# A Fourier layer on one core: stage A's banks and waits in another order, and a halving pass on GpSimd that waits for TensorE instead of VectorE

## The chip, the cores and the metric

One core of one Trainium2 chip runs the whole program. The metric is the device time of one execution in microseconds. The engines are TensorE (PE in the profile, its weight loads PEld), VectorE (DVE), ScalarE (ACT), GpSimd (POOL) and the queue that issues the DMAs (SP).

## The reference

The input x is 4 images of 128 x 128 pixels with 768 channels, in 8 blocks of 96. Cut to what matters:

```python
xf = jnp.fft.rfft2(x.astype(jnp.float32), axes=(1, 2), norm='ortho')
xf = xf.reshape(B, H, W // 2 + 1, NUM_BLOCKS, BLOCK)
xr, xi = (xf.real, xf.imag)
o1r = relu(einsum(xr, w1[0]) - einsum(xi, w1[1]) + b1[0])
o1i = relu(einsum(xi, w1[0]) + einsum(xr, w1[1]) + b1[1])
o2r = einsum(o1r, w2[0]) - einsum(o1i, w2[1]) + b2[0]
o2i = einsum(o1i, w2[0]) + einsum(o1r, w2[1]) + b2[1]
o = softshrink(stack([o2r, o2i]), 0.01)
out = jnp.fft.irfft2(complex(o), s=(H, W), axes=(1, 2), norm='ortho') + x
```

The einsums multiply each block's 96 channels by that block's own 96 x 96 matrices.

## The kernel before, in words

The work is cut into 32 units, one for each image and block of channels, numbered `n`. Two buffers `xs[0]` and `xs[1]` hold the x of an even and of an odd unit; the loops unroll four units. Fourier transforms are matmuls with constant matrices. Each engine has its program written out by hand, in a fixed order, and semaphores alone tie the engines together. One unit goes through these stages:

- **Stage A** (`stage_a`, L749 to L774): the transform along one axis, straight from `xs`, in NA = 24 groups `at` of 4 rows; each group fills one PSUM bank, given by `bank_a`. A group is 4 matmuls in the program and 8 in the trace, since TensorE takes an fp32 matmul in two passes. ScalarE (L508, L509) and VectorE (L646, L647) copy the banks into `spectrum`, mostly in turn. `a_done` counts the groups that TensorE has finished.
- **The first gather**: the layers work on groups `s` of frequencies. For `s = 0` both engines gather from `spectrum` into `whole[0]` and `halved[0]`: VectorE in three parts, the last of which (L661 into `whole`, L662 and L663 into `halved`) comes after all copies of stage A; ScalarE adds L487. L661 raises `early_gathered`, L663 raises `first_halved`.
- **Layers** (stages B, C, D): B is the first matmul (L787 from `whole`, L799 from `halved`), VectorE copies its banks into `mixed` (L669), C is L816, ScalarE and VectorE apply the relu, D is L839 and L849. TensorE waits ahead of its first B matmul for `early_gathered` (L784) and for ScalarE's `whole_gathered`. VectorE also undoes the fold of the previous unit's x here (`unfold_step`, L605 to L611), step by step between its copies.
- **Stages E and F** (`inverse`): the transforms back, in NQ = 24 chunks `q`. E (L866) fills banks 4 to 6 in turn, ScalarE copies the high part (L546), VectorE the low part (L710, raises `low_copied`); F (L876 to L878) adds three products into banks 0, 1 and 7 in turn, and VectorE adds the bank to x (`add`, L700 and L704, raises `f_added`). TensorE issues E of two chunks, then F of the two chunks before them. The last two chunks' F come later (`late`), into banks 2 and 3.

TensorE's order around a unit's end is: layers of `n`; groups 0 and 1 (AHEAD = 2) of stage A of `n + 1`, into banks 2 and 3; E and F of `n`; groups 2 to 23 of stage A of `n + 1`; `late`. Groups 2 to 5 go into banks that E and F have used, so each waits for VectorE to have read that bank; from group 6 on each waits for the group four before it. In VectorE's order the last of `inverse` is: L710 of chunk 22, L710 of chunk 23, `add` of chunk 20, `add` of chunk 21. The 21st `f_added` of a unit is that of chunk 20.

GpSimd folds each x that arrives (`fold`) and, ahead of that, multiplies a third of the columns of the *current* unit's x by 0.5 in place (`halve`, L458: one instruction over 96 x 32 elements a partition). It may do so only after stage A has read that x. Its result is next needed by VectorE's first `add` of the same unit (`x_halved`), after the layers.

Of the kernel before, what the change touches and what calls it, by code (L numbers as in the profile page):

```python
# [43 lines left out]
NA = TILE_ROWS // A_ROWS  # L44
CHUNK = 4
NQ = BLOCK // CHUNK
# [19 lines left out]
def group_rows(t, b):  # L66

    if t < NP:
        return [12 * t + 3 * i + b for i in range(A_ROWS)]
    return [j if j < TILE_ROWS else MIDDLE for j in (12 * t + 3 * i + 3 - b for i in range(A_ROWS))]  # L70
# [89 lines left out]
def fourier_mlp(nc, x, w1, b1, w2, b2, dft, out):  # L160
    with ExitStack() as ctx:
# [3 lines left out]
        def sem(name):  # L165
            return ctx.enter_context(nc.semaphore(name))
# [50 lines left out]
        def bank(i, p=SIZE, n=512):  # L217
            return psum[0:p, i, 0:n]
# [5 lines left out]
        AHEAD = 2  # L224

        def bank_a(at):

            return bank(2 + at if at < AHEAD else (4, 7, 5, 6)[(at - AHEAD) % 4])

        def banks_b(s):  # L230

# [60 lines left out]
        early_gathered, first_halved = sem("early_gathered"), sem("first_halved")  # L292
        whole_gathered, halved_gathered = sem("whole_gathered"), sem("halved_gathered")
        a_done, act_copied, dve_copied = sem("a_done"), sem("act_copied"), sem("dve_copied")
# [5 lines left out]
        e_done, high_copied, low_copied = sem("e_done"), sem("high_copied"), sem("low_copied")  # L300
# [19 lines left out]
        def mirrored(t, lo, hi):  # L320

            return t[:, TILE_ROWS - hi:TILE_ROWS - lo + 1, :][:, ::-1, :]
# [102 lines left out]
        @block.gpsimd  # L425
        def _(pool):
            def fold(m, par):

                t = xs[par]
                steps = (m * 2 + par - 1) * (2 * NFOLD)  # L430
                for i in range(NFOLD):
                    lo, hi = max(i * FOLD_ROWS, 1), i * FOLD_ROWS + (FOLD_ROWS - 1)
                    if i % 2 == 0:
                        pool.wait_ge(x_loaded[par][i // 2], (m + 1) * (16 * TRANSFERS[i // 2]))
                    up, down, twice = t[:, lo:hi + 1, :], mirrored(t, lo, hi), doubled[:, 0:hi + 1 - lo]
                    if i > 0:
                        pool.wait_ge(x_folded[par], m * NFOLD + i)
                    else:

                        ends, odd, twice_odd = t[:, 0:MIDDLE + 1:MIDDLE, 0:BLOCK], t[:, MIDDLE, BLOCK:], doubled[:, FOLD_ROWS - 1, BLOCK:]  # L440
                        pool.tensor_tensor(ends, ends, ends, ALU.add)
                        pool.tensor_tensor(twice_odd, odd, odd, ALU.add)
                        pool.tensor_tensor(t[:, 0, BLOCK:], t[:, 0, BLOCK:], odd, ALU.add)
                    pool.tensor_tensor(twice, down, down, ALU.add).then_inc(pool_steps, 1)
                    pool.tensor_tensor(up, up, down, ALU.add).then_inc(pool_steps, 1)  # L445

                    pool.wait_ge(pool_steps, steps + 2 * (i + 1))
                    if i == 0:
                        pool.tensor_tensor(odd, t[:, 0, BLOCK:], twice_odd, ALU.subtract)
                    pool.tensor_tensor(down, up, twice, ALU.subtract).then_inc(x_folded[par], 1)  # L450


            def halve(n, par):


                part = xs[par][:, :, BLOCK:]
                pool.wait_ge(first_halved, n + 1)
                pool.tensor_tensor(part, part, half[:, :].unsqueeze(2).broadcast_to([SIZE, TILE_ROWS, THIRD]),  # L458
                                   ALU.mult).then_inc(x_halved, 1)

            pool.memset(half[:, :], 0.5).then_inc(half_set, 1)
            pool.wait_ge(half_set, 1)
            halve(0, 0)
            fold(0, 1)
            with pool.Fori(1, PAIRS) as m:
                for par in range(2):

                    pool.wait_ge(x_folded[1 - par], (m + par) * NFOLD)
                    halve(m * 2 + par - 1, 1 - par)
                    fold(m, par)  # L470
            halve(UNITS - 1, 1)

        @block.scalar
        def _(act):
# [28 lines left out]
            def forward(n):  # L503
                for at in A_ACT:
                    act.wait_ge(a_done, n * NA + (at + 1))
                    src = bank_a(at).rearrange("p (s j) -> p s j", s=A_ROWS)
                    rows, third = evict_views(A_ORDER[at])
                    act.activation(rows, src[0:BLOCK], ACT.Copy)  # L508
                    act.activation(third, src[BLOCK:], ACT.Copy).then_inc(act_copied, 1)  # L509
# [55 lines left out]
        def _(dve):  # L565
# [70 lines left out]
            def forward(n):  # L636
                dve.memset(U[0:BLOCK, 0:HALF + 1, SIZE + 2:SIZE + 4], 0.0).then_inc(u_zeroed, 1)
                for at in A_DVE:
                    dve.wait_ge(a_done, n * NA + (at + 1))
                    src = bank_a(at).rearrange("p (s j) -> p s j", s=A_ROWS)  # L640
                    views = evict_views(A_ORDER[at])
                    if len(views) == 3:
                        dve.tensor_copy(views[0], src[0:BLOCK, 0:A_ROWS - 1])
                        dve.tensor_copy(views[1], src[0:BLOCK, A_ROWS - 1:])
                    else:
                        dve.tensor_copy(views[0], src[0:BLOCK])  # L646
                    dve.tensor_copy(views[-1], src[BLOCK:]).then_inc(dve_copied, 1)  # L647
                    if at in (EARLY - 1, EARLY + 1):

                        dve.wait_ge(act_copied, n * len(A_ACT) + EARLY // 2)  # L650
                        dve.wait_ge(dve_copied, n * len(A_DVE) + EARLY // 2)
                        lo, hi = (0, INNER[0]) if at < EARLY else (INNER[1], SIZE)
                        parts = first_parts(lo, hi)
                        dve.tensor_copy(whole[0][0:BLOCK, :, lo:hi], parts[0:BLOCK, 0])
                        dve.tensor_copy(whole[0][BLOCK:SIZE, :, lo:hi], parts[HALF:BLOCK, 1]).then_inc(early_gathered, 1)
                        for y in range(2):
                            dve.tensor_copy(halved[0][y * HALF:(y + 1) * HALF, lo:hi], parts[0:HALF, 1, y])
                dve.wait_ge(act_copied, (n + 1) * len(A_ACT))
                dve.wait_ge(dve_copied, (n + 1) * len(A_DVE))
                parts = first_parts(*INNER)  # L660
                dve.tensor_copy(whole[0][BLOCK:SIZE, :, slice(*INNER)], parts[HALF:BLOCK, 1]).then_inc(early_gathered, 1)  # L661
                dve.tensor_copy(halved[0][0:HALF, slice(*INNER)], parts[0:HALF, 1, 0])  # L662
                dve.tensor_copy(halved[0][HALF:SIZE, slice(*INNER)], parts[0:HALF, 1, 1]).then_inc(first_halved, 1)  # L663
# [83 lines left out]
        def _(pe):  # L747
            def mat(columns):
                return mats[:, columns]  # L749

            def stage_a(m, par, n, first, end, end_of=None):
                for at, g in list(enumerate(A_ORDER))[first:end]:
                    if at % (NA // NP) == 0:
                        pe.wait_ge(x_folded[par], m * NFOLD + 2 * (at // (NA // NP) + 1))
                    if at >= AHEAD + 4:

                        if at % 2 == 0:
                            pe.wait_ge(act_copied, n * len(A_ACT) + (at // 2 - 1))
                        else:
                            pe.wait_ge(dve_copied, n * len(A_DVE) + (at // 2 - 1))  # L760
                    elif end_of is not None and at == AHEAD + 1:

                        pe.wait_ge(f_added, end_of * NF + (NF - 1))
                    elif end_of is not None and at >= AHEAD:

                        pe.wait_ge(low_copied, end_of * NQ + (NQ - 2 if at == AHEAD else NQ + at - AHEAD - 3))
                    for i, j in enumerate(group_rows(*g)):

                        last = pe.matmul(bank_a(at)[:, i * SIZE:(i + 1) * SIZE], xs[par][:, j, :],  # L769
                                         mat(FW_EVEN if g[0] < NP else FW_ODD), start=True, stop=True)  # L770
                        if j == MIDDLE:
                            last = pe.matmul(bank_a(at)[0:BLOCK, i * SIZE:(i + 1) * SIZE], xs[par][:, j, 0:BLOCK],
                                             mat(FW_EVEN), start=True, stop=True)
                    last.then_inc(a_done, 1)  # L774
# [172 lines left out]
```

## Time and profile before

| | us |
|---|---|
| median of 3 runs | 5110.93 (5110.49 to 5112.15) |
| the profiled execution | 5110.49 |
| its span in the trace | 5108.7 |
| TensorE busy | 4994.3 (98%) |
| VectorE busy | 3881.6 (76%) |
| ScalarE busy | 2996.4 (59%) |
| GpSimd busy | 1437.3 (28%) |

The span runs from the first to the last instruction that the profiler saw. Engines overlap, so their shares add up to more than 100%; an engine's idle time counts only where another waits for it. The mean granted clock of TensorE over the span was 0.994 of full speed.

### The profile page before, as it was taken

What the parts mean: (1) busy time and instruction counts of PE and PEld (TensorE: products, weight loads), DVE (VectorE), ACT (ScalarE), POOL (GpSimd) and SP (SyncE); (2) the same over time, 40 slices, a digit from 0 to 9 for tenths busy, and PEclk for the clock granted to TensorE, in tenths of its full rate; (3) what the DMA queues carried; (4) which work ended last, traced back from release to release, by engine and by line L of the source; (5) the groups of instructions that cost most, each with busy time, mean ns of one, the idle gap of its engine ahead of it and who ended that gap; (6) DMA issues with size and microseconds to landing.
All of it is one profiled execution on the core that took longest, in us unless ns stands there. A gap on an engine that the chain in (4) does not pass through costs nothing.

```text
span 5108.7 us, 113601 instructions
## 1 busy us (share of the span) xinstructions
PE 4994.3 (98%) x40128; PEld 4694.0 (92%) x40128; DVE 3881.6 (76%) x6163; ACT 2996.4 (59%) x5409; POOL 1437.3 (28%) x905
## 2 busy tenths in 40 slices
PE   6999999999999999999999999999999999999997
PEld 5999999999999999999999999999999999999996
DVE  4777778777777777777778777788777787777885
ACT  4555665556655566555566555665556655556653
POOL 3033222333123332233331233312333223333120
PEclk8999999999999999999999999999999999999998
DMA  5044422344323444234443234432344422344332
GB/s 113 16 90 105 105 66 57 88 105 105 82 58 83 93 105 102 56 68 90 105 105 68 61 82 105 105 85 62 77 92 105 105 57 65 89 105 105 80 68 57
DMA packets 1699974, 430.34 MB, mean 84 GB/s; under 512 B 1699104, under 2 KB 1699232, under 8 KB 1699360
## 3 DMA queue, kind: packets, MB, share of 16 engines
q1 hardware_dynamic: 1699360, 422.47, 37.4%
q8 instruction: 346, 5.67, 0.5%
q14 instruction: 268, 2.20, 0.1%
HBM read 220.89 MB, written 201.33 MB: 83 GB/s over the span
## 4 chain that ended last, share of the span: by engine, by line
PE 96%; DVE 2%; SPq 1%; issue 1%; ACT 0%; DMA 0%; ACTq 0%; DVEq 0%
PE psum L816 15%; PE psum L787 14%; PE psum L769 13%; PE psum L866 13%; PE psum L839 13%; PE psum L849 9%; PE psum L799 7%; PE psum L876 3%; PE psum L877 3%; PE psum L878 3%; DVE mixed L669 1%; SPq L369 1%; DVE spectrum L647 0%; PE psum L834 0%; PE psum L857 0%
## 5 line engine op out<-in xcount | busy, mean ns | idle before, releaser
L669 DVE COPY mixed<-psum 128x768 f32<-128x768 f32 (+1 forms) x544 | 507.8, 933 | 707.0 <-PE psum L799 705.2
L546 ACT ACTIVATE sums_high<-psum 128x512 fp32r<-128x512 f32 x768 | 459.6, 599 | 730.9 <-PE psum L866 730.9
L816 PEld LDWEIGHTS psum<-mats,mixed 128*128 128x128 f32 x6272 | 744.0, 191 | 121.2 <-issue 113.0
L816 PE MATMUL psum<-mats,mixed 128*128 128x128 f32 x6272 | 841.8, 283 | 0.0
L787 PE MATMUL psum<-w_whole,whole 128*128 128x192 f32 x4160 | 779.3, 329 | 33.0 <-ACT whole L487 13.3
L839 PE MATMUL psum<-w2t,hidden 128*128 128x192 f32 x4160 | 768.2, 327 | 0.0
L769 PE MATMUL psum<-mats,x 128*128 128x128 f32 x6144 | 704.7, 277 | 44.6 <-DVE spectrum L647 28.8
L866 PE MATMUL psum<-mats,spectrum 128*128 128x128 f32 x6144 | 745.1, 275 | 1.7 <-DVE spectrum L676 1.7
L769 PEld LDWEIGHTS psum<-mats,x 128*128 128x128 f32 x6144 | 696.0, 193 | 51.7 <-DVE spectrum L647 29.0
L710 DVE TENSOR_TENSOR sums_low<-psum,sums_high 128x512 fp32r<-128x512 f32 x768 | 531.2, 692 | 247.6 <-ACT sums_high L546 247.3
L787 PEld LDWEIGHTS psum<-w_whole,whole 128*128 128x128 f32 x4160 | 670.9, 196 | 52.2 <-issue 22.9
L866 PEld LDWEIGHTS psum<-mats,spectrum 128*128 128x128 f32 x6144 | 716.2, 192 | 2.4 <-DVE spectrum L676 1.9
L529 ACT ACTIVATE excess<-psum,over 128x768 f32<-128x768 f32 (+1 forms) x544 | 481.8, 886 | 370.3 <-PE psum L849 367.9
L839 PEld LDWEIGHTS psum<-w2t,hidden 128*128 128x128 f32 x4160 | 688.1, 190 | 7.2 <-issue 7.2
L458 POOL TENSOR_TENSOR x<-x,half 128x3072 f32<-128x3072 f32 x32 | 169.8, 5307 | 1730.8 <-DVE halved L663 1730.8
L535 ACT ACTIVATE hidden<-psum,b1t 128x256 f32<-128x256 f32 (+1 forms) x544 | 254.6, 468 | 666.8 <-PE psum L816 666.8
L676 DVE SCALAR_TENSOR_TENSOR spectrum<-psum,excess 128x768 f32<-128x768 f32 (+1 forms) x512 | 481.0, 940 | 109.0 <-ACT excess L529 104.1
L849 PE MATMUL psum<-w2t,middle 64*128 64x192 f32 x4160 | 490.3, 350 | 0.0
L876 PE MATMUL psum<-sums_high,iw_high 128*128 128x260 f32 (+1 forms) x1536 | 461.8, 301 | 0.0
L687 DVE COPY psum<-b_rows 128x768 f32<-128x768 f32 (+1 forms) x480 | 449.9, 937 | 0.0
L450 POOL TENSOR_TENSOR x<-x,doubled 128x640 f32<-128x640 f32 (+1 forms) x248 | 442.7, 1785 | 17.0
L445 POOL TENSOR_TENSOR x<-x 128x640 f32<-128x640 f32 (+1 forms) x248 | 443.8, 1790 | 0.0
(83 smaller groups left out, 7526.3 us busy)
## 6 DMA issues: line engine op xcount, KB each, us to landing
x<-x SPq DMA_DIRECT2D x736, 192.0 KB, 2.9
out<-x SPq DMA_DIRECT2D x736, 192.0 KB, 2.5
x<-x SPq DMA_DIRECT2D x736, 64.0 KB, 2.6
out<-x SPq DMA_DIRECT2D x736, 64.0 KB, 2.2
x<-x SPq DMA_DIRECT2D x32, 144.0 KB, 2.6
w2t<-L_conv_w SPq DMA_DIRECT2D x128, 36.0 KB
out<-x SPq DMA_DIRECT2D x32, 144.0 KB, 2.3
x<-x SPq DMA_DIRECT2D x64, 48.0 KB, 2.3
```

The source lines that it names most:

```text
L529: act.activation(excess[:, :, 0:rows_d(t)], parts_d(t), ACT.Relu, bias=over[:, 0:1]).then_inc(excess_done, 1)
L546: act.activation(sums_high[:, q % RING], bank_e(q), ACT.Copy).then_inc(high_copied, 1)
L669: dve.tensor_copy(mixed[s % 2][:, 0:k], both_b(s)[:, 0:k]).then_inc(b_copied, 1)
L676: dve.scalar_tensor_tensor(dst, parts_d(t), LAMBDA, excess[:, :, 0:rows], op0=ALU.add, op1=ALU.min).then_inc(shrunk, 1)
L710: dve.tensor_tensor(sums_low[:, q % RING], bank_e(q), sums_high[:, q % RING], ALU.subtract).then_inc(low_copied, 1)
L769: last = pe.matmul(bank_a(at)[:, i * SIZE:(i + 1) * SIZE], xs[par][:, j, :], mat(FW_EVEN if g[0] < NP else FW_ODD), start=True, stop=True)
L787: pe.matmul(bank_b(s, k), whole[s % 2][:, k // 2, :, k % 2], w1_whole[par][:, :, :].rearrange("p r o -> p (r o)"), start=k % 2 == 0, stop= ...
L816: last = pe.matmul(out[tile], flat[:, tile * SIZE:(tile + 1) * SIZE], mat(FH), start=True, stop=True)
L839: pe.matmul(sums_d(s, k), hidden[s % 2][:, k // 2, k % 2], w2_tile(par, slice(0, SIZE), 2 * (k // 2)), start=False, stop=False, skip_group ...
L849: last = pe.matmul(sums_d(s, i + 2 * y), middle[s % 2][rows, i], w2_tile(par, rows, 1), start=False, stop=True, skip_group_check=True)
L866: last = pe.matmul(bank_e(q)[:, :, i], U[:, q * CHUNK + i, 4:], mat(IH_FIRST if q * CHUNK < THIRD else IH), start=True, stop=True)
L876: pe.matmul(out, iw_high[:, j], high, start=True, stop=False)
```

## The change

Three edits. Stage A's groups from the third on take banks 7, 4, 5, 6 in turn instead of 4, 7, 5, 6. With that, the wait for VectorE's adds (bank 7) stands at group 2 instead of group 3, group 3 has no wait of its own, and groups 4 and 5 wait as before. And `halve` on GpSimd waits until TensorE has finished all groups of stage A (`a_done`) instead of until VectorE has made its last gather (`first_halved`).

```diff
         def bank_a(at):
-
-            return bank(2 + at if at < AHEAD else (4, 7, 5, 6)[(at - AHEAD) % 4])
+            return bank(2 + at if at < AHEAD else 4 + (at + 1) % 4)
...
                 part = xs[par][:, :, BLOCK:]
-                pool.wait_ge(first_halved, n + 1)
+                pool.wait_ge(a_done, n * NA + NA)
                 pool.tensor_tensor(part, part, half[:, :].unsqueeze(2).broadcast_to([SIZE, TILE_ROWS, THIRD]),
                                    ALU.mult).then_inc(x_halved, 1)
...
-                    elif end_of is not None and at == AHEAD + 1:
+                    elif end_of is not None and at == AHEAD:
 
                         pe.wait_ge(f_added, end_of * NF + (NF - 1))
-                    elif end_of is not None and at >= AHEAD:
-
-                        pe.wait_ge(low_copied, end_of * NQ + (NQ - 2 if at == AHEAD else NQ + at - AHEAD - 3))
+                    elif end_of is not None and at > AHEAD + 1:
+
+                        pe.wait_ge(low_copied, end_of * NQ + (NQ + at - AHEAD - 3))
```

TensorE's program where F of chunk 21 ends and stage A goes on, before. L876 to L878 are F, L769 is stage A, `x0` the x of the next unit; a row with a bracket waits for that semaphore.

```order
L876 MATMUL psum<-sums_high,iw_high 128x252
L877 MATMUL psum<-sums_low,iw_high 128x252
L878 MATMUL psum<-sums_high,iw_low 128x252
L769 MATMUL psum<-mats,x0 128x128 [waits low_copied]
L769 MATMUL psum<-mats,x0 128x128 x3
L763 REGISTER_ALU
L769 MATMUL psum<-mats,x0 128x128 [waits f_added]
L769 MATMUL psum<-mats,x0 128x128 x3
L766 REGISTER_ALU
L769 MATMUL psum<-mats,x0 128x128 [waits low_copied]
L769 MATMUL psum<-mats,x0 128x128 x3
```

The same place in the changed program, where the lines are numbered two lower:

```order
L874 MATMUL psum<-sums_high,iw_high 128x252
L875 MATMUL psum<-sums_low,iw_high 128x252
L876 MATMUL psum<-sums_high,iw_low 128x252
L761 REGISTER_ALU
L767 MATMUL psum<-mats,x0 128x128 [waits f_added]
L767 MATMUL psum<-mats,x0 128x128 x7
L764 REGISTER_ALU
L767 MATMUL psum<-mats,x0 128x128 [waits low_copied]
L767 MATMUL psum<-mats,x0 128x128 x3
```

The wait for `f_added` stands four matmuls of the program earlier, in front of the first group; the first wait for `low_copied` is gone.

GpSimd's program from the end of one fold over the halving to the next fold, before (`x1` is the current unit's x, `x0` the one that arrives):

```order
L450 TENSOR_TENSOR x1<-x1,doubled 128x6x128 [waits pool_steps]
L465 UNCONDITIONAL_BRANCH
L465 ISA
L457 REGISTER_ALU [waits x_folded1]
L458 TENSOR_TENSOR x1<-x1,half 128x96x32 [waits first_halved]
L434 ISA
L441 TENSOR_TENSOR x0<-x0 128x2x96 [waits x_loaded0_0]
```

And in the changed program:

```order
L449 TENSOR_TENSOR x1<-x1,doubled 128x6x128 [waits pool_steps]
L463 UNCONDITIONAL_BRANCH
L463 ISA
L455 ISA [waits x_folded1]
L456 TENSOR_TENSOR x1<-x1,half 128x96x32 [waits a_done]
L433 ISA
L440 TENSOR_TENSOR x0<-x0 128x2x96 [waits x_loaded0_0]
```

Only the semaphore of the halving's wait differs. VectorE's, ScalarE's and SP's programs stand in the same order as before.

## Rows read from the trace of the kernel before

**Rows 1.** Page, parts 1 and 2: busy us and share; granted TensorE clock in tenths.

```profile
PE 4994.3 (98%) x40128; PEld 4694.0 (92%) x40128; DVE 3881.6 (76%) x6163; ACT 2996.4 (59%) x5409; POOL 1437.3 (28%) x905
...
PEclk8999999999999999999999999999999999999998
```

**Rows 2.** Waits: engine, buffer, line <- releaser: us in total, times, longest.

```profile
POOL x L458 <- DVE halved L663: 1730.8, 32, 109.0
```

**Rows 3.** Timeline, stage E/F to stage A: start us, us, engine, line, op, out<-in, count.

```profile
2087.98 1.86 PEld L866 LDWEIGHTS psum<-mats,spectrum 128*128 128x128 f32 x16
...
2090.71 0.69 DVE L710 TENSOR_TENSOR sums_low<-psum,sums_high 128x512 fp32r<-128x512 f32 x1 [0.20 <-ACT sums_high L546]
...
2091.17 8.94 PEld L769 LDWEIGHTS psum<-mats,x 128*128 128x128 f32 x79
...
2091.32 0.54 DVE L700 SCALAR_TENSOR_TENSOR x<-x,psum 128x384 f32<-128x384 f32 x1
2091.78 0.28 DVE L704 TENSOR_TENSOR x<-x,psum 128x128 f32<-128x128 f32 x1
```

**Rows 4.** Timeline, stage A to stage B of the next unit; idle and releaser in brackets.

```profile
2101.82 9.32 PE L769 MATMUL psum<-mats,x 128*128 128x128 f32 x82
...
2112.26 0.27 PE L878 MATMUL psum<-sums_high,iw_low 128*128 128x252 f32 x1
2112.61 0.32 ACT L487 ACTIVATE whole<-spectrum 96x132 f32<-96x132 f32 x1 [0.46 <-DVE spectrum L647]
2112.61 0.22 DVE L661 COPY whole<-spectrum 32x132 f32<-32x132 f32 x1
...
2112.98 1.58 PE L787 MATMUL psum<-w_whole,whole 128*128 128x192 f32 x8 [0.44 <-ACT whole L487]
2113.09 0.22 DVE L663 COPY halved<-spectrum 64x66 f32<-64x66 f32 x1
...
2113.39 5.31 POOL L458 TENSOR_TENSOR x<-x,half 128x3072 f32<-128x3072 f32 x1 [53.53 <-DVE halved L663]
...
2115.46 0.96 DVE L669 COPY mixed<-psum 128x768 f32<-128x768 f32 x1 [0.70 <-PE psum L799]
...
2116.33 2.41 DVE L605 TENSOR_TENSOR x<-x 128x32 f32<-128x32 f32 x1
```

**Rows 5.** Timeline, third and fourth group of the layers, DVE and PE.

```profile
2121.16 1.61 DVE L611 SCALAR_TENSOR_TENSOR x<-x 128x1408 f32<-128x1408 f32 x1
...
2121.97 0.82 PE L799 MATMUL psum<-w_halved,halved 64*128 64x192 f32 x8
...
2122.84 0.96 DVE L669 COPY mixed<-psum 128x768 f32<-128x768 f32 x1
...
2123.92 1.57 PE L787 MATMUL psum<-w_whole,whole 128*128 128x192 f32 x8 [0.27 <-DVE mixed L669]
```

**Rows 6.** Lines by form, VectorE copies: shapes, count, busy us, mean ns, idle.

```profile
L657 DVE COPY halved<-spectrum 64x94 f32<-64x94 f32 x64 | 15.6, 244 | 1.4
...
L657 DVE COPY halved<-spectrum 64x96 f32<-64x96 f32 x64 | 13.0, 204 | 1.4
...
L661 DVE COPY whole<-spectrum 32x132 f32<-32x132 f32 x32 | 7.1, 223 | 1.4
...
L662 DVE COPY halved<-spectrum 64x66 f32<-64x66 f32 x32 | 6.9, 215 | 1.0
```

**Rows 7.** Timeline, a cast on VectorE beside a fold on GpSimd.

```profile
2197.82 1.47 POOL L444 TENSOR_TENSOR doubled<-x 128x768 f32<-128x768 f32 x1 [5.55 <-DMA x<-x]
2198.56 0.83 DVE L628 CAST b_high<-b2t 1x192 fp32r<-1x192 f32 x1
```

**Rows 8.** Timeline, PE alone, first and last unit, at two long idles.

```profile
72.48 1.58 PE L787 MATMUL psum<-w_whole,whole 128*128 128x192 f32 x8 [1.92 <-ACT whole L487]
...
5033.28 5.47 PE L866 MATMUL psum<-mats,spectrum 128*128 128x128 f32 x32 [1.65 <-DVE spectrum L676]
```

**Rows 9.** Windows: stretch, us busy by engine (x), PEclk, DMA share, GB/s.

```profile
72.50:74.50 2.00, 2.00 (x14) 1.78 (x16) 0.28 (x2) 1.95 (x4) 1.56 (x1) 1.00 0.92 164
5033.90:5037.20 3.30, 3.30 (x18) 3.30 (x17) 0.69 (x1) 1.20 (x2) 0.00 (x0) 0.50 0.02 5
```

## The prediction, on record before the result was known

> **What bounds the kernel now.** I read the page first: TensorE is busy for 98% of the span, and its granted clock stands at full speed in nearly all slices [rows 1]. Any idle TensorE time that the change adds is therefore paid in full, unless a later wait swallows it. Then the waits. GpSimd's halving waits 1730.8 us in all, 32 times, for VectorE's L663 [rows 2]; that is idle time of an engine with spare time, and worth nothing by itself. So the question is what TensorE meets at the two places that the change touches, and I read the timeline of one unit there, that of 2113 us. The units repeat nearly to the nanosecond (L605 below has the same 2.40 us in most of them), so one stands for all.
>
> **Edit 1, the wait for the adds one group earlier.** VectorE ends its low copy of the last chunk at 2091.40, and only then adds chunk 20: L700 from 2091.32 by the record, L704 from 2091.78 to 2092.06 [rows 3]. The `f_added` that TensorE waits for comes then. TensorE has issued all of F by 2091.17 and starts group 2 of stage A at that moment, without a pause [rows 3]. Its weight loads go at 8.94 / 79 = 0.113 us, so a group of 8 takes 0.905 us and group 3 is due at 2092.07. In the kernel before, the wait for the adds stands at group 3 and is met just as TensorE reaches it. In the changed kernel it stands at group 2, which TensorE reaches at 2091.17: it idles until 2092.06 + 0.05 for the semaphore, 0.94 us, of which 0.05 was paid before. That leaves 0.89 us a unit. VectorE's adds cannot come sooner, since nothing ahead of them has moved. Queued behind the waiting weight load is all of stage A. Nothing swallows the 0.89: in the middle of stage A the weight loads run without a gap, and the last copies follow TensorE. The wait that goes (for chunk 21's low copy) was met long before and gives nothing. 31 units have this place (the first has no inverse ahead): 31 x 0.89 = **27.6 us**. Its bounds are 26 (0.84 a unit) and 29 (0.94).
>
> **Edit 2, the halving earlier.** Stage A's last matmul ends at 2101.82 + 9.32 = 2111.14 [rows 4]. L663 ends at 2113.31 and the halving starts 0.08 later [rows 4]; with the same delay it will start at 2111.22, and with its 5.31 us end at 2116.53 instead of 2118.70. Two things follow, both from which VectorE instruction meets it.
>
> What it frees: L605 has 32 elements and takes 2.41 us, from 2116.33 to 2118.74, that is until 0.04 us after the halving's end [rows 4]. VectorE is held by GpSimd there. After the change L605 starts as the halving is nearly over and VectorE is 2.2 us ahead. Does TensorE gain? It waits for VectorE once in the layers, at 2123.92 for the third L669 [rows 5]. But that L669 starts at 2122.84, right behind TensorE's own L799, which ends at 2122.79, and VectorE had been free since 2122.77 [rows 5]. The wait is for TensorE's own result, so the gain is 0; its bounds are 0 and 0.3 us a unit, the whole idle in the bracket, and I take 0.
>
> What it holds: in the new place of the halving lie VectorE's copies L661 to L663 [rows 4]. Which kinds of instruction are held? L669, out of PSUM, starts inside the halving and takes its usual 0.96 [rows 4, 5], so copies out of PSUM are not. A cast from SBUF to SBUF of 192 elements took 0.83 us beside a fold; it started at 2198.56, the GpSimd instruction ended at 2199.29, the cast at 2199.39 [rows 7]. It was held to the end, plus 0.10. L661 also goes from SBUF to SBUF, with one source. It also runs at the double rate: 132 elements in 223 ns, where L662 takes 215 for 66, while L657 needs 244 for 94 and only 204 for 96 [rows 6]. So there are a slow and a fast kind of copy, and L661 is of the fast kind. I take it to be held, as the cast is.
>
> The Trainium skill ("SBUF — State Buffer", "Who interferes with whom") has one port pair shared by VectorE and GpSimd, given to one instruction at a time and for its whole length, and it counts fp32 copies and casts in the two-port mode among the claimants. Its page "Vector Engine (DVE) Microarchitecture Reference" (5.1) gives that mode where the outermost dimensions are even or equal; by it L661 (outermost 2) claims the pair and L662 (33 rows against 66 elements) does not. The trace agrees in the rates of rows 6; that L661 itself is held no row shows, as it never met GpSimd.
>
> The price: L661 ended at 2112.83 and will end at 2116.53 + 0.07 = 2116.60 (between the 0.04 of L605 and the 0.10 of the cast). TensorE's first B waits for it, through `early_gathered`; I give 0.10 us from there, so 2116.70 where it was 2112.98 [rows 4]: 3.72 us a unit. Behind it wait L662, L663 and the two late adds, all ahead of L669, which waits for B anyway. ScalarE's gathers are done early, but TensorE's work in the layers cannot be caught up. All 32 units: **119.0 us**; bounds 3.6 and 3.9 a unit, 115 and 125, and 0 if L661 is not held.
>
> **The clock.** The held copy turns an idle of 0.44 us ahead of B [rows 4] into one of 2116.70 - 2112.53 = 4.2 us. At 5033.28 TensorE resumed after 1.65 us of idle, and from 5033.90 to 5037.20 the granted clock was 0.50 (1.2 GHz) [rows 8, 9]: 32 matmuls of E took 5.47 us, where 16 take 1.86 in weight loads [rows 3], so 5.47 - 3.72 = 1.75 us were lost. At 72.48 an idle of 1.92 us did not lower it (1.00, 2.4 GHz) [rows 8, 9]. With 4.2 us I expect the fall in nearly every unit. Part of the half-rate stretch may lie in the idle itself, or it may last longer since the idle does: 0.85 (half the loss) to 2.6 us (one and a half), and I take 1.6. 32 x 1.6 = **51 us**, bounds 27 and 83.
>
> By the Trainium skill ("TensorE: Matmul & The Clock Gate", "What's actually happening") the clock falls after a stretch without work. Rows 8 show one fall after 1.65 us; if a wholly idle stretch were wanted, fewer units would pay, and the time would lie between the main case and the second rival.
>
> **Sum.** From the profiled execution's 5110.49 us (0.4 below the median of the runs): 5110.5 + 27.6 + 119.0 + 51 = **5308 us**, with its own range from 5110.5 + 26 + 115 + 27 = 5279 to 5110.5 + 29 + 125 + 83 = 5347.
>
> **The rivals.**
> - Second case, the copy is held but the clock stays up: 5110.5 + 27.6 + 119.0 = 5257. For it speaks the idle at 72.48, against it the fall at 5033.
> - Third case, L661 is not held, since no row shows a plain fp32 copy meeting GpSimd: then only edit 1 counts, 5110.5 + 27.6 = 5138. Against it speak the cast and the rates of rows 6.
> - Fourth case, on the other side. L661 is not held, and VectorE's 2.2 us gained at L605 shorten the start of the layers on TensorE too, which would need TensorE to run on VectorE's heels there and not the other way round. Price: 32 x 2.2 = 70 us, so 5110.5 + 27.6 - 70 = 5068. It is faster from 0.86 us gained a unit on (27.6 / 32). Against it stands rows 5: the only idle there is 0.27 us and set by TensorE's own L799.
>
> **How the numbers follow.** Main case 0.70, second 0.13, third 0.13, fourth 0.03, and 0.01 for something that cancels to no change. The range of 8 in 10 holds the main and the second case and leaves out the others: 5250 to 5340. Slower by over 0.2% (10 us, about what a measurement of this kernel can tell from no change) is all but the fourth case and the last: 0.96; within 0.2% 0.01; faster 0.03.
>
> **What would show it.** In the profile after: a wait of stage A's first group for L704, 31 times, near 0.9 us; the halving starting 0.1 us behind stage A's last matmul; L661 at 3.9 to 4.0 us instead of 0.22, and L605 at 0.2 to 0.3; TensorE idle ahead of L787 near 4.2 us, 32 times; PEclk below 10 tenths in many slices. L661 at 0.22 would prove the step wrong that carries most of the sum; a mean clock at 0.99 the step on the clock.

## The result: 4.3% slower, the copy held and the clock down

The changed kernel takes 5332.28 us (median of 4 runs, 5329.19 to 5332.87) against 5111.54 us for the kernel before in the same comparison: a ratio of 1.0431, 95% interval 1.0412 to 1.0448. The forecast was 5308 us in a range of 5250 to 5340. In the changed file the lines stand one or two lower: L659 is what was L661, L767 was L769, L785 was L787, L456 was L458, L603 was L605.

The page of the changed kernel: busy time by engine, granted clock in tenths, chain of waits by engine (they answer to [rows 1]).

```profile
PE 5083.8 (95%) x40128; PEld 4762.6 (89%) x40128; DVE 3936.7 (74%) x6163; ACT 2992.3 (56%) x5409; POOL 1434.2 (27%) x905
...
PEclk8999999999999999999999999999999999999998
...
PE 93%; DVE 5%; issue 1%; SPq 1%; ACT 0%; DMA 0%; DVEq 0%
```

TensorE's busy time rose by 89.5 us although it does the same matmuls, and its share of the span fell from 98% to 95%: it both works longer and idles more. The tenths of the clock hide what happens, since a slice of 133 us with a fall of some us in it still shows a 9; the mean granted clock of the run, 0.974 instead of 0.994, shows it.

The waits of TensorE: who waited for whom, us in total, times, longest.

```profile
PE psum L785 <- DVE whole L659: 136.3, 32, 5.7
...
PE psum L767 <- DVE x L702: 20.4, 31, 0.7
```

Both are new: 32 waits for the copy, 31 for the adds. The timeline of the second of them (start us, us, engine, line; idle and releaser in brackets):

```profile
2017.26 0.28 DVE L702 TENSOR_TENSOR x<-x,psum 128x128 f32<-128x128 f32 x1
...
2017.59 4.54 PEld L767 LDWEIGHTS psum<-mats,x 128*128 128x128 f32 x40 [0.86 <-DVE x L702]
```

L702, the second half of the add of chunk 20, ends at 2017.54, and stage A's first weight load of the second part starts at 2017.59 after 0.86 us of idle. It is the wait that was met one group later in [rows 3].

The timeline at the unit's end, answering to [rows 4]:

```profile
2033.77 3.74 PE L767 MATMUL psum<-mats,x 128*128 128x128 f32 x32
...
2037.59 5.31 POOL L456 TENSOR_TENSOR x<-x,half 128x3072 f32<-128x3072 f32 x1 [52.23 <-PE psum L767]
...
2038.98 4.00 DVE L659 COPY whole<-spectrum 32x132 f32<-32x132 f32 x1
...
2043.11 2.92 PE L785 MATMUL psum<-w_whole,whole 128*128 128x192 f32 x8 [4.20 <-DVE whole L659]
```

Stage A ends at 2037.51, the halving starts 0.08 us later, and the copy L659 starts at 2038.98 and ends at 2042.98, 0.08 us behind the halving's end at 2042.90. B starts 0.13 us after that, 4.20 us of idle behind the last F. The copy was held in every unit, and the small add that GpSimd held before (L605, here L603) no longer is (count, duration in ns as least/median/most, first and last start):

```profile
L659 DVE COPY whole<-spectrum x32: 3940/4005/4009, 73.0 to 5152.0; 32x132 f32<-32x132 f32 x32
...
L603 DVE TENSOR_TENSOR x<-x x32: 181/183/192, 246.4 to 5296.1; 128x32 f32<-128x32 f32 x32
```

And the clock, in windows around the same unit (the length of the stretch in us, then the busy time of each engine, TensorE's first; the granted clock is the third number from the end):

```profile
2041.90:2043.10 1.20, 0.00 (x0) 0.00 (x0) 1.17 (x2) 0.00 (x0) 1.00 (x1) 0.50 0.00 0
2043.10:2048.70 5.60, 5.58 (x20) 4.71 (x20) 2.79 (x9) 1.02 (x2) 0.00 (x0) 0.50 0.00 0
2048.80:2055.50 6.70, 6.70 (x53) 5.89 (x51) 4.04 (x5) 4.61 (x10) 0.00 (x0) 1.00 0.18 48
```

The clock fell to 0.50 (1.2 GHz) while TensorE still idled, and 5.6 us of B and what follows ran at half rate: the first eight matmuls of B took 2.92 us, where [rows 4] have 1.58.

### The profile page after: what moved, and what is told of

Its sections match the earlier page's. It is cut to its first block, busy times and chain, and to the rows that moved or that the text cites. A ratio compares the mean times of both kernels' runs of the same rounds, so it can differ in the third digit from the quotient of the medians.

```text
span 5330.0 us, 113601 instructions
## 1 busy us (share of the span) xinstructions
PE 5083.8 (95%) x40128; PEld 4762.6 (89%) x40128; DVE 3936.7 (74%) x6163; ACT 2992.3 (56%) x5409; POOL 1434.2 (27%) x905
## 4 chain that ended last, share of the span: by engine, by line
PE 93%; DVE 5%; issue 1%; SPq 1%; ACT 0%; DMA 0%; DVEq 0%
PE psum L814 14%; PE psum L785 14%; PE psum L767 13%; PE psum L864 13%; PE psum L837 13%; PE psum L847 8%; PE psum L797 7%; PE psum L874 3%; PE psum L875 3%; PE psum L876 3%; DVE whole L659 2%; DVE mixed L667 1%; SPq L368 1%; DVE spectrum L645 0%; DVE sums_low L708 0%
## 5 line engine op out<-in xcount | busy, mean ns | idle before, releaser
L785 PE MATMUL psum<-w_whole,whole 128*128 128x192 f32 x4160 | 839.4, 347 | 144.6 <-DVE whole L659 136.3
L785 PEld LDWEIGHTS psum<-w_whole,whole 128*128 128x128 f32 x4160 | 723.1, 208 | 170.6 <-issue 169.1
L767 PE MATMUL psum<-mats,x 128*128 128x128 f32 x6144 | 708.1, 277 | 64.7 <-DVE spectrum L645 28.5
L767 PEld LDWEIGHTS psum<-mats,x 128*128 128x128 f32 x6144 | 695.8, 193 | 78.1 <-DVE spectrum L645 28.7
L456 POOL TENSOR_TENSOR x<-x,half 128x3072 f32<-128x3072 f32 x32 | 169.8, 5307 | 1759.6 <-PE psum L767 1759.6
L797 PE MATMUL psum<-w_halved,halved 64*128 64x192 f32 x4160 | 463.9, 339 | 0.0
L440 POOL TENSOR_TENSOR x<-x 128x192 f32<-128x192 f32 x31 | 15.7, 508 | 1626.2 <-DMA x<-x 1626.2
```

The source lines that it names most:

```text
L785: pe.matmul(bank_b(s, k), whole[s % 2][:, k // 2, :, k % 2], w1_whole[par][:, :, :].rearrange("p r o -> p (r o)"), start=k % 2 == 0, stop= ...
L797: last = pe.matmul(bank_b(s, i + 2 * y), halved[s % 2][rows, :, i], w1_halved[par][rows, :, :].rearrange("p r o -> p (r o)"), start=False, ...
```

## The experiments

Eight kernels, in two groups, each against the kernel before on the same chip (medians 5110.67 and 5111.46 us).

**Edit 1 alone.** The changed kernel, with the halving's wait as it was:

```diff
-                pool.wait_ge(a_done, n * NA + NA)
+                pool.wait_ge(first_halved, n + 1)
```

> Edit 1 alone (banks 7, 4, 5, 6 and the wait for the adds at stage A's group 2), the halving waits for the first gather as before. Theory (the three terms add: 0.89 us of wait, 3.72 us of held copy and about 2.3 us of half clock a unit): only the first is left, 31 x 0.89 = 28 us over before, about 5139 us, a wait of the first stage A group in the second part for L704, clock 0.99. Rival (the wait is swallowed in stage A and the trace's idle there is not paid): 5112 us.

Measured: 5139.86 us, ratio 1.0055 (1.0038 to 1.0072), 29 us over before. Its wait:

```profile
PEld psum L767 <- DVE x L702: 26.8, 31, 0.9
...
PE psum L767 <- DVE x L702: 20.5, 31, 0.7
```

Between the records of matmuls there are 20.5 us of idle, since a matmul's record reaches on into the gap; the gaps between weight loads, 26.8 us, are nearer to the 29 us lost. The rival falls: nothing in stage A swallows it.

**Edit 2 alone.** The kernel before, with the halving's wait changed:

```diff
-                pool.wait_ge(first_halved, n + 1)
+                pool.wait_ge(a_done, n * NA + NA)
```

> Edit 2 alone (the halving waits for stage A's last matmul), banks and waits of stage A as before. Theory, terms that add: 119 us for the held copy and some 75 us of half clock, about 5305 us. Variant of it (the cost of the clock depends on where the half-rate stretch falls, and evens the unit out to 163.84 us as in the changed kernel): the same 5330 us as the changed kernel. Rival (the held copy alone, the clock costs nothing): 5231 us.

Measured: 5288.36 us, ratio 1.0347 (1.0330 to 1.0364). That is 178 us over before, and none of the three numbers: more than the held copy alone, less than both the sum and the variant. Its clock in three units in a row:

```profile
2188.20:2194.90 6.70, 4.74 (x17) 3.87 (x18) 3.86 (x8) 0.45 (x2) 1.75 (x1) 0.50 0.00 0
...
2352.00:2358.70 6.70, 5.99 (x20) 4.70 (x20) 3.86 (x10) 1.40 (x3) 0.50 (x1) 0.50 0.00 0
2511.70:2515.70 4.00, 0.00 (x0) 0.00 (x0) 3.99 (x1) 2.39 (x5) 3.93 (x1) 1.00 0.00 0
2515.80:2519.10 3.30, 3.26 (x10) 2.83 (x12) 1.78 (x6) 0.00 (x0) 0.00 (x0) 0.50 0.00 0
```

In the first two the clock is at 0.50 for 6.7 us, of which 4.7 and 6.0 us meet a working TensorE; in the third it falls late, for 3.3 us. So the price of the clock differs from unit to unit here, as it does not in the changed kernel.

**The copy in two pieces.** Edit 2 alone, and:

```diff
-                dve.tensor_copy(whole[0][BLOCK:SIZE, :, slice(*INNER)], parts[HALF:BLOCK, 1]).then_inc(early_gathered, 1)
+                dve.tensor_copy(whole[0][BLOCK:SIZE, 0, slice(*INNER)], parts[HALF:BLOCK, 1, 0])
+                dve.tensor_copy(whole[0][BLOCK:SIZE, 1, slice(*INNER)], parts[HALF:BLOCK, 1, 1]).then_inc(early_gathered, 1)
```

> Edit 2 alone, and VectorE's last copy into whole[0] written as two copies of 33 x 2 elements (66 each, the form that took 215 ns for 66, the slow rate). Theory (only the copy at the double rate is held by GpSimd): neither piece is held, each takes 0.21 us beside the halving, TensorE starts B 0.2 us later than before, 32 x 0.2 = 7 us, about 5118 us, clock 0.99. It shows too what the earlier halving is worth once L605 is free: theory 0; rival (2.2 us of VectorE on the path): 5050 us. Second rival (every copy from SBUF to SBUF is held): as edit 2 alone, above 5230 us.

Measured: 5113.28 us, ratio 1.0005 (0.9995 to 1.0014): no change from before. The timeline:

```profile
2112.51 5.31 POOL L458 TENSOR_TENSOR x<-x,half 128x3072 f32<-128x3072 f32 x1 [50.83 <-PE psum L770]
...
2113.89 0.21 DVE L661 COPY whole<-spectrum 32x66 f32<-32x66 f32 x1
2114.03 0.20 DVE L662 COPY whole<-spectrum 32x66 f32<-32x66 f32 x1
...
2114.36 1.57 PE L788 MATMUL psum<-w_whole,whole 128*128 128x192 f32 x8 [0.54 <-DVE whole L662]
...
2117.71 0.18 DVE L605 TENSOR_TENSOR x<-x 128x32 f32<-128x32 f32 x1
```

The two copies of 66 elements (L661 and L662 here) take 0.21 and 0.20 us in the middle of the halving. The same elements in one instruction took 4.0 us. So it is the form of the copy that decides whether GpSimd holds it: the one at the double rate is held, the one at the single rate is not. By the rule of the Trainium skill ("Vector Engine (DVE) Microarchitecture Reference", 5.1) only the first takes the two-port mode; this run agrees.

Splitting the copy also made it shorter, so its size is a rival. It is not that short instructions slip through: in the kernel before, L624 works on 96 elements from SBUF to SBUF and takes 0.19 us at the least, and beside a fold it was held until 0.06 us behind the fold's end:

```profile
605.07 1.82 POOL L450 TENSOR_TENSOR x<-x,doubled 128x768 f32<-128x768 f32 x1
605.17 1.78 DVE L624 TENSOR_SCALAR w2t<-w2t 64x96 f32<-64x96 f32 x1
```

A copy of 66 elements at the double rate was not tried. In the third run L605 takes 0.18 us instead of 2.41, VectorE has 2.2 us more, and the time is not lower: its hold in the kernel before cost nothing.

**TensorE kept busy in the gap.** The changed kernel, and ahead of TensorE's wait for `early_gathered`:

```diff
                     pe.wait_ge(f_added, n * NF)
+                    for _ in range(16):
+                        pe.matmul(bank(0)[:, 0:SIZE], mat(FH), mat(FW_EVEN), start=True, stop=True)
                     pe.wait_ge(early_gathered, (n + 1) * 3)
```

> The changed kernel with 16 extra matmuls of 128 x 128 whose result nobody reads, into bank 0 ahead of TensorE's wait for the first gather: 32 passes x 0.113 = 3.6 us of work in the 4.2 us in which TensorE stood idle. The copy is still held, so the start of B does not move. Theory (the half clock costs 2.3 us a unit): the clock stays at 0.99 and the time falls to 5111 + 28 + 119 = 5258 us. Rival (the idle alone makes up the loss and the clock costs nothing): 5332 us.

Measured: 5256.55 us, ratio 1.0286 (1.0269 to 1.0303). More work, and 76 us less than the changed kernel. L779 are the extra matmuls:

```profile
2172.75 5.31 POOL L456 TENSOR_TENSOR x<-x,half 128x3072 f32<-128x3072 f32 x1 [51.71 <-PE psum L767]
2173.91 3.73 PE L779 MATMUL psum<-mats 128*128 128x128 f32 x32
2174.14 4.00 DVE L659 COPY whole<-spectrum 32x132 f32<-32x132 f32 x1
2178.27 1.57 PE L787 MATMUL psum<-w_whole,whole 128*128 128x192 f32 x8 [0.63 <-DVE whole L659]
```

The copy is held as before (4.00 us) and in 26 of the 32 units B starts where it did, 5.5 us behind the halving's start, but the mean granted clock is 0.994, as in the kernel before. In the other six, one at the end of each pass of the loop over four units, TensorE reaches the extra matmuls late, after an idle for which the profile shows no cause, and they end behind the copy:

```profile
2011.77 4.00 DVE L659 COPY whole<-spectrum 32x132 f32<-32x132 f32 x1
...
2013.32 3.83 PE L779 MATMUL psum<-mats 128*128 128x128 f32 x32 [1.61 <-issue]
...
2016.99 1.31 PE L787 MATMUL psum<-w_whole,whole 128*128 128x192 f32 x7
```

The copy ends at 2015.77 and B starts 1.22 us behind it, not 0.13; over the six units this comes to 9.7 us. So the 76 us gained are somewhat less than the price of the clock in the changed kernel, and 5256.55 - 5139.86 = 117 us somewhat more than that of the held copy. The section on the prediction takes both from the traces.

**The halving in four pieces.** The changed kernel, and:

```diff
+                rows = TILE_ROWS // 4
+                for i in range(4):
+                    piece = part[:, i * rows:(i + 1) * rows]
+                    last = pool.tensor_tensor(piece, piece, half[:, :].unsqueeze(2).broadcast_to([SIZE, rows, THIRD]), ALU.mult)
+                last.then_inc(x_halved, 1)
```

> The changed kernel with the halving written as four instructions of 24 rows each. Each should take about 5.31 / 4 = 1.33 us; the copy into whole[0] starts 1.39 us behind the first, inside the second. Theory (VectorE is held only to the end of the GpSimd instruction that runs): the copy ends about 2.75 us behind the halving's start instead of 5.39, B starts 2.6 us earlier than in the changed kernel, the idle is 1.5 us and the clock mostly stays up: 5111 + 28 + 32 x 1.1 = 5174 us. Rival (VectorE does not get in between instructions that follow each other closely, and is held to the end of the fourth): 5332 us or a little more.

Measured: 5146.34 us, ratio 1.0067 (1.0050 to 1.0083), 28 us below the theory. A piece took 1.46 us and not a quarter of 5.31, which moved the seam between the first two to where the copy (L662 here) arrives:

```profile
2123.79 5.78 POOL L459 TENSOR_TENSOR x<-x,half 128x768 f32<-128x768 f32 x4 [52.69 <-PE psum L770]
...
2125.17 0.22 DVE L662 COPY whole<-spectrum 32x132 f32<-32x132 f32 x1
...
2125.54 1.57 PE L788 MATMUL psum<-w_whole,whole 128*128 128x192 f32 x8 [0.43 <-ACT whole L488]
```

```profile
L662 DVE COPY whole<-spectrum x32: 222/223/1522, 72.9 to 4968.4; 32x132 f32<-32x132 f32 x32
...
L459 POOL TENSOR_TENSOR x<-x,half x128: 1458/1466/1508, 71.6 to 4971.2; 128x768 f32<-128x768 f32 x128
```

The first piece starts at 2123.79 and ends 1.46 later, at 2125.25; the copy starts at 2125.17 and takes 0.22. Its median over all units is 0.223 us. In three units it took up to 1.522 us: it missed the seam and was held for a piece. VectorE does get in between GpSimd instructions that follow each other; that it mostly found the seam here is the luck of 0.1 us, so this run bounds the hold to one piece and does not price it.

**Both edits, the copy in two pieces.** The changed kernel with the third experiment's diff.

> The changed kernel, both edits, with VectorE's last copy into whole[0] in two pieces at the slow rate. Theory (the held copy is the root of the held time and of the half clock, and the terms add): what edit 1 alone gave, 5140 us, clock 0.99. Rival (the earlier halving does more harm than the hold, for instance through TensorE's slower clock by itself): above 5160 us.

Measured: 5141.20 us, ratio 1.0057 (1.0041 to 1.0074), the time of edit 1 alone, with the clock at 0.994. Take away the hold of that one copy of 0.22 us a unit, and 191 of the 221 us are gone.

**The wait for the adds one group later.** The kernel before, and:

```diff
-            return bank(2 + at if at < AHEAD else (4, 7, 5, 6)[(at - AHEAD) % 4])
+            return bank(2 + at if at < AHEAD else (4, 5, 7, 6)[(at - AHEAD) % 4])
...
-                    elif end_of is not None and at == AHEAD + 1:
+                    elif end_of is not None and at == AHEAD + 2:
...
-                        pe.wait_ge(low_copied, end_of * NQ + (NQ - 2 if at == AHEAD else NQ + at - AHEAD - 3))
+                        pe.wait_ge(low_copied, end_of * NQ + (NQ - 2, NQ - 1, None, NQ)[at - AHEAD])
```

> The kernel before with banks 4, 5, 7, 6, so that the wait for the adds stands one group later than before, two later than in the changed kernel. Theory (the adds were met just as group 3 came due, 0.05 us late): nothing left to wait for, 31 x 0.05 = 1.5 us less than before, which this measurement can't tell from none: 5109 us, no idle of stage A for the adds. Rival (each group of delay is worth 0.9 us): 5083 us.

Measured: 5111.59 us, ratio 0.9999 (0.9989 to 1.0009). Moving the wait one group ahead costs 29 us, moving it one group back gives nothing that can be measured: in the kernel before it stood just where it is met.

**Half the extra matmuls.** As the fourth, with `range(8)` in place of `range(16)`.

> The changed kernel with 8 extra matmuls ahead of the wait for the first gather, results unread: 16 passes, 1.8 us of work, about 2.4 us of idle left in place of 4.2. Theory (the fall of the clock needs an idle well over 2 us in most units, as 1.65 us lowered it once and 1.92 us once did not): falls in some units only, between 5258 and 5332 us, say 5285 us. Rival a (2.4 us is too short): 5258 us. Rival b (any idle over 1.6 us lowers it): 5332 us.

Measured: 5273.48 us, ratio 1.0316 (1.0299 to 1.0333), between the two rivals, 17 us above the run with 16. Two units of it:

```profile
2020.20:2023.40 3.20, 3.20 (x17) 3.20 (x16) 3.12 (x6) 0.15 (x1) 1.64 (x1) 0.50 0.02 5
2508.00:2515.00 7.00, 5.24 (x37) 4.37 (x38) 6.24 (x11) 2.32 (x5) 1.55 (x1) 1.00 0.00 0
```

Around 2020 the clock fell, for 3.2 us; in the unit around 2510 it did not. With 2.4 us of idle it falls in 18 of the 32 units, with 4.2 us in all.

## Why the prediction was right, and where its sum was off

**What bounds the kernel.** Right: the idle that the change adds on TensorE shows in the time. Of the 119 us forecast for the held copy, only what was not hidden by an older stall was paid, as below.

**Edit 1.** Forecast 27.6 us, measured 29 alone, with 26.8 us of idle between the weight loads.

**Edit 2, what it frees.** Forecast 0 [rows 5]. The third and the sixth run show no gain: 1.0005 of the kernel before, and the time of edit 1 alone.

**Edit 2, what it holds.** That L661 would be held was an inference from a cast of another line [rows 7] and from the rates of [rows 6]; the changed kernel's trace shows it directly, and the third run that it hangs on the form of the copy. The delays were right to some hundredths: the copy ended 0.08 us behind the halving (forecast 0.07), B started 0.13 behind it (0.10).

The forecast of 119.0 us was somewhat too high. In the kernel before TensorE waits 13.3 + 11.3 = 24.6 us ahead of B's first matmuls:

```profile
PE psum L787 <- ACT whole L487: 13.3, 26, 1.9
...
PE psum L787 <- ACT whole L480: 11.3, 6, 2.1
```

With edit 1 alone the same two waits are 13.3 + 12.7 = 26.0 us, and in the changed kernel 136.3 us. The held copy added 110 us. The prediction read one unit and took it for all 32, but the six at the loop's end had waited about 1.9 us already, long after their copy was done:

```profile
1954.08 0.22 DVE L661 COPY whole<-spectrum 32x132 f32<-32x132 f32 x1
...
1956.10 1.57 PE L787 MATMUL psum<-w_whole,whole 128*128 128x192 f32 x8 [2.07 <-ACT whole L480]
```

In the changed kernel B starts 0.13 us behind the copy in these units too: their stall passes while the copy is held and is not paid on top. What causes the stall is not shown; in the fourth run TensorE stands idle there and waits for nothing that the profile shows.

**The clock.** Here the sum was mis-sized: 51 us forecast, 81 measured, just within its bounds of 27 and 83. TensorE was busy for 5083.8 us in the changed kernel and for 81.4 us less with edit 1 alone, with the same matmuls:

```profile
PE 5002.4 (97%) x40128; PEld 4695.4 (91%) x40128; DVE 3875.9 (75%) x6163; ACT 2996.1 (58%) x5409; POOL 1437.3 (28%) x905
```

So 29 + 110 + 81 = 220 of the 221 us are accounted for. The term that was too small is the 1.6 us a unit, a middle between half the loss at 5033 and one and a half times it. The windows of the result show a stretch at half rate of 1.2 + 5.6 = 6.8 us, where [rows 9] have 3.3, and only 1.2 us of it fell into the idle. With edit 2 alone the clock's part is 5064.0 - 4994.3 = 69.7 us, 2.2 a unit, as its half-rate stretches fell differently from unit to unit:

```profile
PE 5064.0 (96%) x40128; PEld 4750.7 (90%) x40128; DVE 3939.5 (74%) x6163; ACT 2995.5 (57%) x5409; POOL 1435.2 (27%) x905
```

In the changed kernel they do not. From B's first matmul to a fixed later one of the same unit (L856, in the changed kernel L854), the kernel before takes 2202.09 - 2112.98 [rows 4] = 89.11 us:

```profile
2202.09 0.84 PE L856 MATMUL psum<-real_kw,mats 128*128 128x192 f32 x2
```

and the changed kernel 2134.84 - 2043.11 = 91.73 us:

```profile
2134.84 0.83 PE L854 MATMUL psum<-real_kw,mats 128*128 128x192 f32 x2
```

2.62 us more, and within 0.03 us of that in ten units in a row. The halvings of the changed kernel start at a fixed distance, here the two that follow the one at 2037.59:

```profile
2201.45 5.31 POOL L456 TENSOR_TENSOR x<-x,half 128x3072 f32<-128x3072 f32 x1 [53.10 <-PE psum L767]
...
2365.28 5.31 POOL L456 TENSOR_TENSOR x<-x,half 128x3072 f32<-128x3072 f32 x1 [51.52 <-PE psum L767]
```

163.86 and 163.83 us, and from there to the end of the loop always within 0.03 of 163.84. With edit 2 alone they don't:

```profile
2184.64 5.31 POOL L458 TENSOR_TENSOR x<-x,half 128x3072 f32<-128x3072 f32 x1 [52.14 <-PE psum L769]
...
2347.19 5.31 POOL L458 TENSOR_TENSOR x<-x,half 128x3072 f32<-128x3072 f32 x1 [50.87 <-PE psum L769]
...
2510.32 5.31 POOL L458 TENSOR_TENSOR x<-x,half 128x3072 f32<-128x3072 f32 x1 [50.88 <-PE psum L769]
```

162.55 and 163.13. The kernel before has 156.56 us from unit to unit:

```profile
1798.30 5.31 POOL L458 TENSOR_TENSOR x<-x,half 128x3072 f32<-128x3072 f32 x1 [51.71 <-DVE halved L663]
...
1954.86 5.31 POOL L458 TENSOR_TENSOR x<-x,half 128x3072 f32<-128x3072 f32 x1 [51.42 <-DVE halved L663]
```

and 158.53 us from the second of these to the halving at 2113.39 in [rows 4]: a unit at the loop's end is longer. In the changed kernel those units stand out no more. The clock's price counted this way is 32 x 2.62 = 84 us, near the 81 from the busy times. Edit 1 costs 29 us alone and 5332.28 - 5288.36 = 44 us on top of edit 2. That would follow if edit 1 moves the unit's length to where every fall of the clock is a long one; that unit length and clock settle on each other is read from these starts, and why they do was not tried.

**The range.** The upper end of 5340 was 8 us above the result. That the forecast of 5308 was off by no more than 24 us is partly luck: the clock's term was 30 us too low and the held copy's 9 us too high. The main case's own range of 5279 to 5347 was the better founded one: the clock came out near its upper bound, and the range of 8 in 10 had cut that end.

**The rivals.** The second (no fall of the clock) is what the fourth run builds: 5257 forecast, 5256.55 measured. That they agree to a microsecond is luck, since the run holds 9.7 us of lateness at the loop's end and a held copy of some 110 us, not 119. The third (L661 not held) is the sixth run: 5138 forecast, 5141.20 measured. The fourth falls with [rows 5] and the third run: 2.2 us more of VectorE did not shorten TensorE's path at all.

## What to carry to other kernels

When a GpSimd instruction is moved, list the VectorE instructions that fall under its new place, and look at their kind and shape, not their length: a copy of 0.22 us held up TensorE for 3.7 us because it read and wrote SBUF at the double rate, and split into two of an odd shape it was not held at all. A wait for GpSimd that looks idle and earlier work that looks free are worth nothing unless a critical engine waits for them. Read more than one unit before you multiply: six of 32 already had a stall at the same place, and it hid part of the new wait. And an idle that is added to TensorE costs more than its length once it is long enough to lower the clock: here 4.2 us of it cost another 2.5 on average, and filling it with throwaway matmuls gave 76 us back.

## What the runs showed of the hardware that was not expected

The price of the clock is not a constant of the idle: the same 4.2 us cost 2.2 us a unit with edit 2 alone (69.7 / 32) and 2.5 (81.4 / 32) with both edits, where the unit's length stood at 163.84 us. Cutting a GpSimd instruction of 5.31 us into four gave pieces of 1.46 us, 5.78 in all, and VectorE's copy slipped in at the seam. Two short copies in a row, 0.21 and 0.20 us by their records, started 0.14 us apart and took 0.34 us together, so splitting the copy cost about 0.12 us of VectorE and nothing that the run's time shows.
